# Self-attention of a decoder: root-mean-square work one slot earlier, projection of the values behind that of queries and keys, output projection one slot later

## The diff under test

In each sequence's eight slots: `vs` moves from slot 5 to slot 7, behind `qk1`; `oself` moves from slot 2 to slot 3; the two sums of squares move from slots 0 and 1 to slots 7 and 0, the logarithm and exponential that give the root from slot 2 to 1, and its refinement and the two scalings from slots 3, 3 and 4 to 2, 2 and 3. `qkT0` and `qkT1` stay in slots 4 and 5. The waits for the low parts of activations and weights go with the first user, which is now `qk0`. No operation is added or removed.

```diff
-            put(v + 2, "oself", t - 2)
+            put(v + 3, "oself", t - 2)
             put(v + 4, "qkT0", t + 1)
             put(v + 5, "qkT1", t + 1)
-            put(v + 5, "vs", t + 2)
             put(v + 6, "qk0", t + 2)
             put(v + 7, "qk1", t + 2)
+            put(v + 7, "vs", t + 2)
...
-                    if r == 2 and 0 <= t + 1 < B:
+                    if r == 1 and 0 <= t + 1 < B:
                         take_rms(t + 1)
...
-                    if r in (0, 1) and 0 <= t + 1 < B:
-                        sum_squares(t + 1, r)
-                        if r == 1:
-                            dve.wait_ge(sq_sum, 2 * t + 4)
-                            nc.vector.tensor_scalar(rms[:], rms[:], 1.0 / 64, RMS_EPS * RMS_EPS, ALU.mult, ALU.max).then_inc(rms_max, 1)
-                    if r == 3 and 0 <= t + 1 < B:
+                    if r == 7 and 0 <= t + 2 < B:
+                        sum_squares(t + 2, 0)
+                    if r == 0 and 0 <= t + 1 < B:
+                        sum_squares(t + 1, 1)
+                        dve.wait_ge(sq_sum, 2 * t + 4)
+                        nc.vector.tensor_scalar(rms[:], rms[:], 1.0 / 64, RMS_EPS * RMS_EPS, ALU.mult, ALU.max).then_inc(rms_max, 1)
+                    if r == 2 and 0 <= t + 1 < B:
                         refine_root(t + 1)
-                    if r in (3, 4) and 0 <= t + 1 < B:
-                        norm_qk(t + 1, r - 3)
+                    if r in (2, 3) and 0 <= t + 1 < B:
+                        norm_qk(t + 1, r - 2)
...
                     elif kind == "vs":
-                        pe.wait_ge(xT_low, b + 1)
-                        pe.wait_ge(qkv_low, 1)
                         for s in range(ND):
                             last = product(bank[:, s * D:s * D + D], [...])
                     elif kind in ("qk0", "qk1"):
                         s = int(kind[2])
+                        pe.wait_ge(xT_low, b + 1)
+                        pe.wait_ge(qkv_low, 1)
```

## What the kernel has to compute

```python
xn = _layernorm(x, ln_g, ln_b)
q = split_heads(xn @ Wq.T)
k = split_heads(xn @ Wk.T)
v = split_heads(xn @ Wv.T)
q = _rmsnorm(q, q_gamma) * SCALE      # x / max(sqrt(sum(x*x)) * 64**-0.5, 1e-8) * gamma
k = _rmsnorm(k, k_gamma)
attn = softmax(einsum('bhid,bhjd->bhij', q, k))
out = einsum('bhij,bhjd->bhid', attn, v)
return out @ Wo.T + bo                # x = layernorm(x + this)
```

## The kernel as it stood

| | before |
|---|---|
| median of three runs | 1695.09 us |
| the profiled execution, its own time | 1694.94 us |
| its span in the trace | 1693.2 us |
| PE, DVE, ACT, POOL busy, share of the span | 85%, 72%, 60%, 53% |
| granted TensorE clock, mean | 0.926 |
| 20 to 100 us of the span (self-attention): PE busy of 80 us | 56.1 us |
| the same stretch: DVE busy | 57.6 us |
| 160 to 180 us: PE busy of 20 us | 20.0 us |

### One profiled run, no edit

One profiled execution on the slowest core, in us unless ns is written; L12 is line 12 of the kernel. 1 busy time (PEld: TensorE's weight loads), 2 busy tenths in 40 slices (PEclk: granted clock), 3 DMA queues, 4 the chain that ended last, 5 costly groups with the idle time before them and its releaser, 6 DMA issues. The chain is left out here.

```text
span 1693.2 us, 29045 instructions
## 1 busy us (share of the span) xinstructions
PE 1445.1 (85%) x9778; PEld 1190.9 (70%) x9778; DVE 1217.7 (72%) x2550; ACT 1019.9 (60%) x2476; POOL 894.0 (53%) x898
## 2 busy tenths in 40 slices
PE   4778999999999998699999993488989759987881
PEld 4656777777777776589999993245656459987881
DVE  5677766666667665659999996598989717665665
ACT  4666565555556554327878783577777535565663
POOL 3654454444444444038999982176877610555551
PEclk8899999999999999599999997599999968998895
DMA  4000000000000000474565652343434221255464
GB/s 150 26 26 7 32 2 7 8 2 8 7 2 8 1 2 1 157 268 178 203 241 200 238 190 118 136 147 131 143 119 139 75 75 51 88 187 187 152 185 161
DMA packets 53828, 171.60 MB, mean 101 GB/s; under 512 B 13546, under 2 KB 22708, under 8 KB 45236
## 3 DMA queue, kind: packets, MB, share of 16 engines
q1 hardware_dynamic: 44852, 145.63, 24.2%
q0 software_dynamic: 8832, 24.13, 4.6%
HBM read 151.12 MB, written 18.61 MB: 100 GB/s over the span
## 5 line engine op out<-in xcount | busy, mean ns | idle before, releaser
L307 POOL TENSOR_TENSOR a_pexp<-a_pexp,a_rsum 128x384 f32<-128x384 f32 (+1 forms) x320 | 246.1, 787 | 302.6 <-DVE a_rsum L524 302.6
L1549 PE MATMUL m_ps<-m_xT,m_w1s 128*128 128x256 f32 x1848 | 286.9, 294 | 30.2 <-issue 28.7
L397 ACT ACTIVATE a_pexp<-a_ps,a_nmax 128x384 f32<-128x384 f32 (+1 forms) x320 | 180.9, 565 | 171.6 <-DVE a_nmax L520 171.1
L1567 PE MATMUL m_ps<-m_w2s,m_hs 128*128 128x256 f32 x1848 | 280.3, 289 | 3.4 <-DVE m_hs L1387 2.2
L1549 PEld LDWEIGHTS m_ps<-m_xT,m_w1s 128*128 128x128 f32 x1848 | 253.2, 198 | 35.4 <-issue 32.4
L1567 PEld LDWEIGHTS m_ps<-m_w2s,m_hs 128*128 128x128 f32 x1848 | 248.9, 196 | 5.8 <-issue 3.3
L520 DVE TENSOR_REDUCE a_nmax<-a_ps 128x1 f32<-128x384 f32 (+1 forms) x320 | 154.0, 523 | 71.0 <-PE a_ps L621 70.0
L1789 POOL TENSOR_TENSOR s_hc<-s_h,s_bc_rows 128x1024 f32<-128x1024 f32 x64 | 150.9, 2361 | 79.9 <-DVE s_h L2031 79.7
L1015 POOL DMA_INDIRECT m_xrow<-table,m_row_from x92 | 92.5, 1006 | 155.3 <-DVE m_row_from L1301 129.5
L2031 DVE TENSOR_TENSOR_SCAN s_h<-s_dps,s_inp 128x512 f32<-128x512 f32 x128 | 149.1, 1207 | 0.0
L637 PE MATMUL a_ps<-a_ident,a_pexp 128*128 128x128 f32 x896 | 144.2, 273 | 3.4 <-ACT a_pT L256 3.0
(11 more groups left out here) (336 smaller groups left out, 3403.3 us busy)
## 6 DMA issues: line engine op xcount, KB each, us to landing
s_bc_rows<-s_bc_table SPq DMA_DIRECT2D x64, 512.0 KB, 3.7
m_w<-in_down SPq DMA_DIRECT2D x29, 1024.0 KB, 7.0
m_w<-in_up SPq DMA_DIRECT2D x23, 1024.0 KB
m_w<-in_up SPq DMA_DIRECT2D x24, 512.0 KB
m_w<-in_down SPq DMA_DIRECT2D x24, 512.0 KB
m_w<-results SPq DMA_DIRECT2D x4, 1024.0 KB, 8.1
m_fin<-results SPq DMA_DIRECT2D x4, 1024.0 KB, 7.9
tokens<-in_x SPq DMA_DIRECT2D x8, 256.0 KB, 6.7
```

Source lines behind the costliest of these rows:

```text
L307: nc.gpsimd.tensor_tensor(pexp[:, r, 0:n], pexp[:, r, 0:n], rsum[:, r:r + 1].to_broadcast([128, n]), ALU.mult).then_inc(normed, 1)
L397: nc.scalar.activation(pexp[:, r, 0:n], ps_s[score_bank(u)][:, 0:n], ACT.Exp, bias=nmax[:, r:r + 1], accum_out=sums[:, r:r + 1]).then_inc( ...
L1549: last = nc.tensor.matmul(ps_hid[ft % RING], w1s[wb][wp][:, k, ft * 128:(ft + 1) * 128], xT[:, j % 2, xp, k, :], start=(k == 0 and wp == 0 ...
L1567: last = nc.tensor.matmul(ps_y[j % 2][:, s, :], hs[hp][:, ft % RING, s * 128:(s + 1) * 128], w2s[wb][wp][:, ft, :], start=(ft == 0 and s = ...
```

## On the chip

About level: a run takes 0.20% more time than it did.

| | before | after |
|---|---|---|
| median, executions | 1696.05 us, 42 | 1700.11 us, 42 |
| lowest to highest | 1688.70 to 1705.05 | 1690.26 to 1707.44 |
| ratio, 95% interval | | 1.0020, 1.0011 to 1.0029 |
| span of the profiled execution | 1693.2 us | 1703.3 us |

What follows compares the result with a forecast made beforehand. No engine is full in the self-attention; each sequence is one loop through all. Terms: -1.5 + 2.5 - 1.5 = -0.5 us, with another half microsecond allowed for VectorE's work leaving slots 0 and 1: 1694.0 us, range 1689.5 to 1698.5.

Steps and rivals of the forecast that it cites:

- TensorE's wait of 2.86 us for the scaled queries and keys, ahead of their transposes, goes.: Self-attention, before slot 4's transposes: PE's 2.86 us wait for VectorE's scaling is taken away by earlier root and first scaling.
- Behind it the queries' projection waits until VectorE has read bank 6: Self-attention, behind slot 4's transposes: the queries' projection, now first, waits for bank 6, whose read still ends at 119.93 us.
- The rival that the forecast named: Before slot 4: VectorE's longer list delays bank 6's read 1 us; six sequences lose 0.75 us each, 1699.5 us; slower: 0.2.
- The steady sequences gain 0.25 us each, 1.5 us in all.: Self-attention loop: queries as if started at 122.77 instead of 123.13, 0.36 us less, 0.25 after a handover, times six sequences.
- In the filling the 4.67 us wait shrinks by the values' 2.8 us, net gain 1.5 us.: Pipeline filling: the 4.67 us wait shrinks by 2.8 us; bank 6's wait takes back about half, leaving 1.5 us gained.
- The stretch from 149 to 158 us and all behind it stay.: Behind the steady self-attention: the forecast had the saturated stretch after 160 us and the other layers stay, no change.
- 2.5 us lost to chunks of weights that precede the roots on ScalarE.: ScalarE, roots directly behind slot 0: weight casts in three sequences, 0.62 us in two, about twice that in the third.

## Looking back

### Why the prediction was wrong

The forecast was 1694.0 us, 1.1 us under the 1695.09 us that the kernel before had taken, with a range up to 1698.5. The 42 executions gave 1700.11 us against 1696.05, ratio 1.0020 (1.0011 to 1.0029): outside the range and to the other side.

**Main cause: the values' projection went behind queries and keys.** The change has three parts: the roots' part (sums of squares, root and scaling of queries and keys a slot earlier), the values' move (their projection behind that of queries and keys instead of ahead), and the output projection's move (one slot later). They pull in opposite directions. With the roots' part alone the kernel took 0.9923 of the time before (0.9901 to 0.9944). With the output projection's move added, 0.9962 (0.9945 to 0.9980). With the values' move added to the roots instead, 1.0002 (0.9985 to 1.0018). With all three, 1.0020 (1.0011 to 1.0029). The values' move thus costs about 0.8% on the roots' part and 0.6% on top of roots and output projection. The output projection's move costs 0.4% without the values' move and 0.2% with it; the first is at the edge of the intervals and the second within them. Together they take more than the roots give. One profile of each kernel says the same of the first 180 us: the first scores of the cross-attention start at 177.98 us before, 174.79 with the roots alone, 175.40 with roots and output, 180.21 with roots and values, 180.69 with all. The values' move is 5.3 and 5.4 us of this: 2.5 and 2.0 before the first scores, 2.2 and 1.6 in the eight slots behind them, and the rest later.

Point by point:

- *TensorE's wait of 2.86 us for the scaled queries and keys, ahead of their transposes, goes.* Right. Its waits for them fell from 17.2 to 2.3 us between 35 and 146 us. The roots' part alone brought them to 3.6.
- *Behind it the queries' projection waits until VectorE has read bank 6, the PSUM bank that it shares with the transposes, at about the same time as before.* Right. The read ended 12.66 us behind slot 0's scores before (119.93 less 107.27) and 12.18 after (119.97 less 107.79); the wait is 0.93 us. The rival that the forecast named, bank 6 read 1 us later, did not happen. That its price, 1699.5 us, lies near the 1700.11 measured is chance.
- *The steady sequences gain 0.25 us each, 1.5 us in all.* Right in sign, too small: from slot 0 to slot 40 the changed kernel took 92.62 us against 96.66. The gain is the roots' part: alone it took 89.29 us there, with the output projection's move 90.03, with the values' move 92.89. The term was mis-sized because it took the values' 2.84 us as a fixed duration. It was one mostly at 1.2 GHz: in the kernel before the clock fell behind the 2.86 us wait in each of the middle sequences (0.91 over 87 to 107 us, and 0.55 from 121 to 123 us). From the queries' projection to the next sequence's first scores the changed kernel took 5.85 us (101.94 to 107.79) at full clock and 7.45 us (120.02 to 127.47) where the clock had fallen. The Trainium skill, TensorE: Matmul & The Clock Gate, What's actually happening, says that the throttled state is the default and activity lifts it. The traces agree: in the filling of the changed kernel the 512-column products start every 0.43 us behind the idle stretch (from 29.61 us) and every 0.23 us after a run of them (from 32.17 us).
- *In the filling the 4.67 us wait shrinks by the values' 2.8 us, net gain 1.5 us.* Wrong, and this step carries most of the miss, 5.4 us between the forecast and the trace: the first scores start 3.94 us later. The forecast had the values' projection as free filler beside the computing of the root, and put nothing for what it does to the root itself. The root is taken on ScalarE behind the reading of the next sequence's transposes, in both kernels (root at 21.64 us before, 23.31 after). Those transposes share bank 5 with the values. So with the values behind the keys, the transposes first had to wait for the values' copy (0.68 us), and the root went later with them instead of running beside the values: its sums were ready at 20.24 us, and it did not start until 23.31. Of the 1.67 us by which it started later than before, about 0.85 is this wait; the other 0.8 is products ahead of it that ran longer at the low clock in this execution. The Trainium skill, PSUM — Partial Sum Buffer, Engine vs sequencer instructions, calls the queues of ScalarE and VectorE strict FIFO. The trace agrees: the root started behind the reading of the transposes, which stands ahead of it on ScalarE. Behind the transposes of the queries and keys, the next projection then started after 2.93 us in all three traces with the values behind and after 1.99 us in all four with the roots' part and the values ahead, since the queries wait for bank 6 and the values do not. Putting the values ahead for the two sequences of the filling alone brought the first scores back by 2.15 us, and the whole kernel to 0.9976 (0.9957 to 0.9995). The other 1.8 us appear with the roots' part, which was expected to cost nothing here: with it alone the first scores start at 32.81 us instead of 30.91. Its own share is 0.4 us, for the second scaling now stands behind the layer norm's statistics on VectorE. The rest went with the clock, 0.51 instead of 0.88 in the 5 us behind; the 24 products there took 6.33 us instead of 4.89. They took 5.06 us in another kernel with the same order in the filling (roots and output projection moved), so whether the new order or the single execution lowered the clock stays open.
- *The stretch from 149 to 158 us and all behind it stay.* Wrong. The keys' projection of the cross-attention starts in slot 51, right where the output projection was put, and in its bank. It waited 1.00, 2.05 and 2.05 us for VectorE's addition in the three traces with the output projection in slot 3, and 0.35 or 0.36 us in three with it in slot 2; the other two with it in slot 2 show no wait there. Slots 48 to 56 took 20.94, 20.38 and 20.24 us there, and 18.08, 18.17, 18.16, 19.39 and 19.27 us in the five traces with the earlier place: 1.9 us in the mean, though a low clock is in some of each.
- *2.5 us lost to chunks of weights that precede the roots on ScalarE.* Not isolated by any run.

What stays open: the whole times differ by more than the traces of the first 180 us do. The values' move costs 10 to 13 us by the ratios and 5.3 to 5.4 by the traces. With the roots alone the whole kernel gained 0.8% (about 13 us by its ratio, 11 by the medians, four executions), while its trace is ahead by only 3.2 us at 178 us and 3.1 us at the cross-attention's end. That trace is of the slowest of its executions, 1694.07 us where the other three took 1686.32 to 1688.33, and only 0.9 us faster than the profiled execution of the kernel before. The order of the kernels is nearly the same by either measure. Part of the difference can be the spread of single executions: the second mixture of experts, code that no kernel changed, took from 251.1 to 261.4 us between its first and last product in the eight traces. Why the medians move by more than the changed stretch was not found.

### What to carry to other kernels

Before moving a block of independent work behind its neighbours, ask what it had been covering and whose buffer it holds; here it covered the reading of a bank, and by holding another bank it delayed the very chain that it was to run beside. Split a change of several moves into its parts and time them one by one: this change of +0.2% holds a part worth -0.8%. Look at the filling and the crossover between stages with the same care as at the steady loop, for a move that gains a little in each of six rounds can lose it all in one of those.

### What the hardware showed that was not expected

- A wait of 2.86 us went with more than its own loss: behind it the values' projection ran mostly at 1.2 GHz. With waits of 1.67, 0.89 and 0.93 us in its place, 3.5 us together, the clock stayed at 1.00 for a whole sequence (91 to 108 us), though in the next one, with the same three waits and one of 0.77 us more, it fell again (0.50 from 122 to 124 us).
- Executions of one unchanged kernel lay 16 us apart (1688.70 to 1705.05 us). Over 44 executions of the changed kernel the mean granted clock and the time go together (correlation -0.69).
- For the first 17 us the clock column reads 1.00, but the products run at half rate there: a 512-column product starts every 0.43 us in the changed kernel's first queries (13.83 to 18.09 us) and every 0.23 us later. The rate rose at 17.1 to 18.6 us in the eight traces, and the same first 24 products took from 6.1 to 7.0 us.
